# A graph-transformer layer: query features stored by token, key sums on GpSimd, score biases added once, and the key product from rounded halves

## The diff under test

**Query features by token.** `feat` has two slots. SyncE stores the query half of `feat` straight into `q_table`, with one token on a partition. The two transposes of `kv` and ScalarE's `keep_q` are gone.

**Key sums on GpSimd.** `ks_acc` is 128x256 now. After `deviation(t)` GpSimd adds the key half of `feat` of tile t - 3 to it (`key_add`, L617). The products with `real_row` are gone. After the projection one product with `ones` sums `ks_acc` over the partitions, and ScalarE copies it as `key_row`.

**Key product from rounded halves.** ScalarE rounds the key features (`keys_hi`) and the normalized rows (`rows_hi`). VectorE makes the rests (`keys_lo`, L1090, and `rows_lo`, L1095). `kv` is six fp32r products, where it was two f32 ones, and stands behind `turn_over`.

**Score biases.** The bias product L1566 is gone. The sum of both biases is added to `er_all` once, behind the projection.

**Join.** GpSimd multiplies `dq` by `key_row` (`keyed`, L672), three tiles ahead. VectorE reduces that by head, adds 1e-6 (`guarded`), inverts, and scales `dq` in place (`shared`). TensorE only turns `dq` over (`turned_q`, two transposes), and ScalarE copies the result into `qn` (`queried`). `key_sums`, `by_feature` and `widened` are gone.

```diff
@@ SyncE, projection
             def q_store(t, slot):
-                sp.wait_ge(s("pj_qf"), t + 1)
-                sp.dma_start(rows(q_table, t), q_out[:, slot, :]).then_inc(s(f"qf_st{slot}"), 16)
+                sp.wait_ge(s("pj_kf"), t + 1)
+                sp.dma_start(rows(q_table, t), feat[:, slot, 0:2 * P]).then_inc(s(f"qf_st{slot}"), 16)
@@ GpSimd, projection
                 pool.tensor_tensor(ag2[:, slot, 1:2], ag2[:, slot, 1:2], power[:], ALU.pow).then_inc(s("st_inv"), 1)
-            turns(pool, deviation)
+                if later(t, 3):
+                    key_add(t - 3, 1 - slot, P)
+
+            def key_add(t, slot, n):
+                apart(pool, s("pj_kf"), t + 1)
+                if not later(t, 1):
+                    pool.tensor_copy(ks_acc, feat[:, slot, 2 * P:4 * P]).then_inc(s("pj_ks"), 1)
+                    return
+                apart(pool, s("pj_ks"), t)
+                pool.tensor_tensor(ks_acc[0:n, :], ks_acc[0:n, :], feat[0:n, slot, 2 * P:4 * P], ALU.add).then_inc(s("pj_ks"), 1)
+            turns(pool, deviation, peeled=2)
+            for t in range(NT - 3, NT):
+                key_add(t, t % 2, min(P, N - t * P))
@@ GpSimd, join
             LAG = RG + 4
+
+            def keyed(t):
+                j = t % PLACES
+                pool.wait_ge(*past(f"jn_in{j}", 48 * (t // PLACES + 1)))
+                if t >= 2:
+                    pool.wait_ge(s("jn_den"), 4 * t - 6)
+                pool.tensor_tensor(wide[:, t % 2, :], dq[:, j].rearrange("p c n -> p (c n)"), key_row, ALU.mult).then_inc(s("jn_n"), 1)
+            for t in range(3):
+                keyed(t)
             for t in range(NT):
...
                 pool.tensor_tensor(v, v, power[:], ALU.pow).then_inc(s("jn_inv"), 1)
+                if t + 3 < NT:
+                    keyed(t + 3)
@@ ScalarE, projection
-            def keep_q(t, slot, r):
...
+            def keys_hi(t, slot):
+                act.wait_ge(s("pj_kf"), t + 1)
+                wait_past(act, s("pj_kv"), t, 2)
+                act.activation(kf_hi[:, slot, :], feat[:, slot, 2 * P:4 * P], ACT.Copy).then_inc(s("pj_khi"), 1)
+
+            def rows_hi(t, j):
+                act.wait_ge(s("pj_xn"), t + 1)
+                wait_past(act, s("pj_kv"), t, 2)
+                act.activation(xn_hi[:, j % 2, :], xs[:, j, :], ACT.Copy).then_inc(s("pj_rhi"), 1)
...
+            act.activation(key_row, bank[5][:, 0:2 * P], ACT.Copy).then_inc(s("g_out"), 1)
@@ ScalarE, join
+            def queried(t):
+                act.wait_ge(s("jn_b"), t + 1)
                 if t >= 2:
+                    act.wait_ge(s("jn_mm"), t - 1)
+                act.activation(qn[:, t % 2].rearrange("p c t -> p (c t)"), bank[5][:, 0:2 * P], ACT.Copy).then_inc(s("jn_qn"), 1)
             divided(0)
+            queried(0)
+            divided(1)
             for t in range(NT + 2):
                 if t + 1 < NT:
-                    widened(t + 1)
-                if t + 1 < NT:
-                    divided(t + 1)
+                    queried(t + 1)
                 if t >= 2:
                     turned(t - 2)
+                if t + 2 < NT:
+                    divided(t + 2)
@@ VectorE, projection
+            def features(t, slot, r):
                 dve.wait_ge(s("pj_kexp"), t + 1)
-                wait_past(dve, s("pj_kv"), t, 1)
+                wait_past(dve, s("pj_ks"), t, 2)
+                if later(t, 2):
+                    dve.wait_ge(s(f"qf_st{slot}"), r * 16)
+                    dve.wait_ge(s("pj_khi"), t - 1)
+                dve.scalar_tensor_tensor(feat[:, slot, :], bank[4], 0.0, ex_flat, ALU.max, ALU.add).then_inc(s("pj_kf"), 1)
+            def keys_lo(t, slot):
+                dve.wait_ge(s("pj_khi"), t + 1)
+                dve.tensor_tensor(kf_lo[:, slot, :], feat[:, slot, 2 * P:4 * P], kf_hi[:, slot, :].bitcast(F32), ALU.subtract)\
+                    .then_inc(s("pj_klo"), 1)
+            def rows_lo(t, j):
+                dve.wait_ge(s("pj_rhi"), t + 1)
+                dve.tensor_tensor(xn_lo[:, j % 2, :], xs[:, j, :], xn_hi[:, j % 2, :].bitcast(F32), ALU.subtract).then_inc(s("pj_rlo"), 1)
@@ VectorE, turn
+            dve.tensor_tensor(er_all, er_all, blr[:, 2 * H:3 * H].unsqueeze(1).broadcast_to([P, NT, H]), ALU.add).then_inc(s("er_biased"), 1)
+            dve.wait_ge(s("er_biased"), 1)
...
-            for c in range(2):
-                for b in range(4):
-                    r_ = slice(b * HD, (b + 1) * HD)
-                    last = dve.tensor_copy(key_cols[r_, c, 4 * c + b:4 * c + b + 1], ks_acc[r_, c:c + 1])
@@ VectorE, join
                 dve.wait_ge(s("jn_n"), t + 1)
-                dve.tensor_scalar(r_den[:, j, H:2 * H], bank[5][:, 2 * P:2 * P + H], 1e-6, None, ALU.add).then_inc(s("jn_den"), 1)
+                dve.tensor_reduce(r_den[:, j, H:2 * H], wide[:, t % 2, :].rearrange("p (h d) -> p h d", d=HD), AX.X, ALU.add)\
+                    .then_inc(s("jn_den"), 1)
...
             def shared(t):
-                dve.wait_ge(s("jn_b"), t + 1)
-                if t >= 2:
-                    dve.wait_ge(s("jn_mm"), t - 1)
-                dve.tensor_tensor(qn[:, t % 2], dq[:, t % PLACES], bank[5][:, 0:2 * P].rearrange("p (c t) -> p c t", c=2), ALU.mult)\
-                    .then_inc(s("jn_qn"), 1)
+                j = t % PLACES
+                dve.wait_ge(s("jn_den"), 4 * t + 4)
+                by_head = dq[:, j].rearrange("p c (h d) -> p (c h) d", d=HD)
+                dve.tensor_tensor(by_head, by_head, r_den[:, j, H:2 * H].unsqueeze(2).broadcast_to([P, H, HD]), ALU.mult)\
+                    .then_inc(s("jn_qs"), 1)
@@ TensorE, projection
-                pe.matmul(dst, ones[0:1, :], blr[0:1, :], start=True, stop=False)
...
+            def kv(t, slot):
+                pe.wait_ge(s("pj_rlo"), t + 1)
+                pe.wait_ge(s("pj_klo"), t + 1)
                 opened, closed = not later(t, 1), not not_last(t)
                 for c in range(2):
-                    product(key_sum[c], [(kf[:, c * P:(c + 1) * P], xs[:, j, :])], opened, closed)
-                for c in range(2):
-                    last = product(bank[5][:, 2 * P + c:2 * P + c + 1], [(kf[:, c * P:(c + 1) * P], real_row[:, bass.ds(t, 1)])])
+                    cols = slice(c * P, (c + 1) * P)
+                    last = split_product(key_sum[c], [(kf_hi[:, slot, cols], kf_lo[:, slot, cols], xn_hi[:, slot, :], xn_lo[:, slot, :])],
+                                         opened, closed)
                 last.then_inc(s("pj_kv"), 1)
@@ TensorE, turn and join
+            pe.wait_ge(s("pj_ks"), NT)
+            product(bank[5][:, 0:2 * P], [(ones[:], ks_acc)]).then_inc(s("g_mm"), 1)
...
+            def turned_q(t):
+                pe.wait_ge(s("jn_qs"), t + 1)
+                if t:
+                    pe.wait_ge(s("jn_qn"), t)
                 for c in range(2):
-                    last = product(bank[5][:, c * P:(c + 1) * P], [(wide[:, t % 2, c * P:(c + 1) * P], ident[:])])
+                    last = pe.transpose(bank[5][:, c * P:(c + 1) * P], dq[:, t % PLACES, c, :], ident[:])
```

More of the change, by code:

```diff
@@ L54 @@
 GIVE_LAG = 4
+SPLIT_AT = 22600
 HALF = D // 2 + H // 2
@@ L264, in gps_layer @@
             wlr_hl = sb_early("wlr_hl", [P, KC, 2, 2 * H])
+            sb_early("below", [P, SPLIT_AT - (4 * KC * D + 4 * D + KC * 4 * H)])
+            xn_hi, xn_lo = (sb_early(f"xn_{n}", [P, 2, D]) for n in ("hi", "lo"))
+            kf_hi, kf_lo = (sb_early(f"kf_{n}", [P, 2, 2 * P]) for n in ("hi", "lo"))
         w1_hi = [sb(f"w1_hi{c}", [P, X * XF], F32R) for c in range(KC)]
@@ L743, in _ @@
             proj_hi(0, 0)
-            turns(act, proj)
+            turns(act, proj, NT, 4)
             features(NT - 1)
-            keep_q(NT - 1, (NT - 1) % 2, (NT - 1) // 2)
+            keys_hi(NT - 1, (NT - 1) % 2)
             act.wait_ge(s("pj_kv"), NT)
@@ L1068, in proj @@
                 if later(t, 1):
-                    features(t - 1)
+                    features(t - 1, 1 - slot, (r * 2 - 1 if j == 0 else r * 2 if j < 3 else r * 2 + 1))
+                    keys_lo(t - 1, 1 - slot)
                 dve.wait_ge(s("sc_mm"), t + 1)
@@ L1079, in proj @@
                     .then_inc(s("pj_vout"), 1)
-                if later(t, 1):
-                    key_add(t - 1)
+                rows_lo(t, j)
                 if not_last(t):
@@ L1090, in _ @@
             below(NT - 1)
-            features(NT - 1)
-            key_add(NT - 1)
+            features(NT - 1, (NT - 1) % 2, (NT - 1) // 2)
+            keys_lo(NT - 1, (NT - 1) % 2)
             dve.wait_ge(s("sc_out"), NT)
+            dve.tensor_tensor(er_all, er_all, blr[:, 2 * H:3 * H].unsqueeze(1).broadcast_to([P, NT, H]), ALU.add).then_inc(s("er_biased"), 1)
+            dve.wait_ge(s("er_biased"), 1)
             for i in range(3):
@@ L1594, in proj @@
                 scores(t, slot)
-                if later(t, 1):
-                    kv(t - 1, (j - 1) % 4)
                 if not_last(t):
```

(10 more changed lines are left out.)

116 lines of the change are left out of this document (40 added, 76 removed).

## The computation

```python
xn = _layernorm(x)
# graph branch: scores el[src] + er[dst], softmax over the edges of a destination, weighted sum of feat_v[src]
er = einsum('nhf,hf->nh', xn @ W_dst + b_dst, attn_r)
# linear attention, 8 heads, 32 features per head
q_prime = elu(q @ random_matrix) + 1
k_prime = elu(k @ random_matrix) + 1
kv = einsum('bshd,bshf->bhdf', k_prime, v)
z = einsum('bshd,bhdf->bshf', q_prime, kv)
normalizer = einsum('bshd,bhd->bsh', q_prime, k_prime.sum(axis=1))
z = z / (normalizer[..., None] + 1e-06)
x = x + graph(xn) + z @ W_out + b_out
x = x + experts(_layernorm(x))      # top 2 of 8 experts per token
```

## Baseline

| | us |
|---|---|
| median of 3 runs | 2637.53 (2632.41 to 2639.71) |
| the profiled execution: time | 2638.22 |
| the profiled execution: span | 2636.4 |
| busy TensorE, VectorE | 2248.7, 1685.3 |
| busy GpSimd, ScalarE | 1265.3, 1048.8 |

### One profiled run, no edit

How to read it: one execution, slowest core, us unless ns; L and a number is a source line. 1 busy time by engine, 2 the same in 40 slices (tenths; PEclk the granted TensorE clock), 3 DMA queues, 4 the chain that set the end, 5 groups by cost and what they waited for, 6 DMA issues and landing times. The chain is left out here.

```text
span 2636.4 us, 49572 instructions
## 1 busy us (share of the span) xinstructions
PE 2248.7 (85%) x11641; PEld 1672.0 (63%) x11665; DVE 1685.3 (64%) x3935; ACT 1048.8 (40%) x2822; POOL 1265.3 (48%) x1431
## 2 busy tenths in 40 slices
PE   5699999977996398999898898988778775998998
PEld 4577777754664265666666666666456555887887
DVE  4544444437996298998878888887466662443444
ACT  1111111115653165565555555554445432332333
POOL 0000000027775276776666677770146464554554
PEclk9899999987998699999989999999788777999999
DMA  4122222247776276777677777771978544665665
GB/s 152 35 70 70 70 62 69 70 126 224 226 222 177 79 214 193 217 217 196 191 196 205 203 205 214 208 216 53 342 199 210 153 135 128 219 218 170 212 215 180
DMA packets 200299, 445.44 MB, mean 169 GB/s; under 512 B 46086, under 2 KB 72070, under 8 KB 200044
## 3 DMA queue, kind: packets, MB, share of 16 engines
q0 software_dynamic: 94784, 309.82, 40.7%
q1 hardware_dynamic: 95124, 124.23, 15.4%
q10 hardware_dynamic: 10136, 8.39, 1.0%
HBM read 352.33 MB, written 94.70 MB: 170 GB/s over the span
## 5 line engine op out<-in xcount | busy, mean ns | idle before, releaser
L633 POOL DMA_INDIRECT arena<-v_table,idx x832 | 817.6, 983 | 383.7 <-issue 207.6
L1677 PE MATMUL ps<-arena 128*128 128x260 f32 x3328 | 913.8, 413 | 12.4 <-DVE ps L1223 12.0
L1677 PEld LDWEIGHTS ps<-arena 128*128 128x128 f32 x3328 | 608.6, 198 | 143.4 <-issue 55.2
L782 ACT ACTIVATE arena<-ps x832 | 502.7, 604 | 299.4 <-issue 185.0
L1226 DVE TENSOR_TENSOR arena<-arena,ps 128x512 f32<-128x512 f32 x832 | 555.5, 669 | 0.0
L1510 PE MATMUL ps<-ident,arena 128*128 128x128 f32 x1170 | 198.8, 283 | 63.9 <-DMA arena<-tab,e_idx 34.7
L605 POOL TENSOR_SCALAR ag<-ag 128x1 f32<-128x1 f32 x49 | 10.8, 221 | 487.1 <-DVE ag L1032 487.0
L1505 PE MATMUL ps<-arena 128*128 128x24 bf16 (+4 forms) x1602 | 233.6, 271 | 6.8 <-DVE key_cols L1120 3.0
L1477 DVE TENSOR_TENSOR xt_lo<-ps,xt_hi 128x512 fp32r<-128x512 f32 x112 | 77.5, 692 | 243.1 <-ACT xt_hi L875 243.1
L1139 DVE TENSOR_SCALAR arena<-ps,p_no 128x512 bf16<-128x512 f32 x208 | 154.9, 745 | 118.8 <-PE ps L1505 118.4
L773 ACT ACTIVATE arena<-arena 128x24 bf16 x832 | 179.6, 216 | 101.2 <-issue 91.4
(11 more groups left out here) (276 smaller groups left out, 3816.3 us busy)
## 6 DMA issues: line engine op xcount, KB each, us to landing
arena<-in_x SPq DMA_DIRECT2D x98, 256.0 KB, 2.9
tab<-arena SPq DMA_DIRECT2D x98, 256.0 KB, 4.9
arena<-v_table,idx POOLq DMA_INDIRECT x832
v_table<-arena SPq DMA_DIRECT2D x49, 260.0 KB, 2.9
agg<-arena SPq DMA_DIRECT2D x49, 260.0 KB
arena<-agg SPq DMA_DIRECT2D x49, 260.0 KB, 4.2
q_table<-arena SPq DMA_DIRECT2D x49, 128.0 KB, 2.8
dq<-q_table SPq DMA_DIRECT2D x49, 128.0 KB, 4.1
```

The source lines that it names most:

```text
L633: pool.indirect_dma_start(vg[:, v * U + i, :], None, v_table, bass.IndirectOffsetOnAxis(ap=idx[:, j, i:i + 1], axis=0))\
L782: act.activation(halves(fin[:, bass.ds(room, DH)], HALF), halves(ps[:, bass.ds(room, 2 * D)], D)[:, :, 0:HALF], ACT.Copy).then_inc(s("act_ ...
L1677: return pe.matmul(sums[h], hot[:, i // V, i % V, :], vg[:, b * U + i, h * HALF:(h + 1) * HALF], start=False, stop=(i == U - 1), skip_grou ...
```

## Timing with the edit

The kernel now needs 2.2% less time.

| | before | after |
|---|---|---|
| median (range) | 2635.38 us (2632.41 to 2639.71, 4 runs) | 2579.57 us (2571.32 to 2581.77, 4 runs) |
| ratio to before | | 0.9775, 95% interval 0.9752 to 0.9798 |
| profiled execution: time, span | 2638.22, 2636.4 | 2579.25, 2577.4 |
| busy TensorE, VectorE | 2248.7, 1685.3 | 2147.3, 1767.0 |
| busy GpSimd, ScalarE | 1265.3, 1048.8 | 1319.7, 1079.7 |

The forecast was 2577.8. The total is right, but two of its terms are far off. The differences are taken within the two profiled executions.

The account below looks back on a forecast made before the run. TensorE's own instructions were taken to bound the projection; in the join GpSimd takes TensorE's place in quiet tiles. 2638.2 - 62.4 (projection) - 3 (turn) + 5 (join) = 2577.8 us; own range 2568 to 2588, with rivals 2560 to 2608.

Parts of the forecast that it names:

- the cover is 0.35 us, thin: Projection: `keys_lo` opens `kv` at about 3.75, TensorE comes at 4.1; each microsecond over the cover costs 49.
- the port rival: Projection: `key_add` starts first and blocks `keys_lo`, `kv` opens 0.25 to 0.3 late, +15, 2593 us; chance 0.25.
- The projection, sums: Projection: 2.66 us of TensorE work removed, 1.36 added, net -1.30 per tile, period 8.35, -62.4 over 48.
- GpSimd's product: GpSimd's 128x256 instruction, `key_add` or `keyed`, taken as 0.6 us, hidden by idle time in the projection.
- the slower rival: GpSimd's two-input instruction takes 1.5 us, delaying `kv` and the join's tiles: +24, 2662 us; chance 0.03.
- The turn: Behind the projection: score split runs beside the last `kv`, key-sum copies go; -3 us, from -5 to 0.
- The start of the join: `keyed(0)` waits for the clearing, ending near 1860; first `mixed_in` at 1868 instead of 1864.15; +3, 0 to +6.
- The body of the join: Join: GpSimd sets quiet tiles at 4.7 against 4.52, +4; with `route` turns -5 and weight splits +3.
- the join pays more: Join: `keyed` and the power meet VectorE's sums, 0.5 us more in each of 49 tiles, 2603 us; chance 0.12.
- The rival that the join gets cheaper: Join: GpSimd's additions overlap, quiet tiles fall under 4.52, 0.25 less in 40 tiles, 2563 us; chance 0.08.
- The turns with `route`: Join: in seven turns TensorE stands behind VectorE and `key_sums` leaves the path, 7 x 0.70 = -5.
- The weight splits' +3: Join: in eight turns with a weight split VectorE is full and gets 0.4 more each, +3.

Follow-up runs that it names:

- e1: Changed kernel with GpSimd's `key_add` made to wait for VectorE's `keys_lo` of the same tile: 2566.20 us, 0.9739 of the kernel before.
- e4: Changed kernel with the join's first three `keyed` products ahead of GpSimd's wait for the clearing of `token_of`: 2567.19 us, 0.975 of the kernel before.
- e6: Changed kernel with two more f32 products of 8 columns per join tile on TensorE, into columns nothing reads: 2590.38 us, 0.982 of the kernel before.
- e3: Changed kernel with the bias product back in each tile's scores and the one addition behind the projection removed: 2581.64 us, 0.9807 of the kernel before.
- e2: Changed kernel with the key product as f32 again, without the rounded halves: 2572.26 us, 0.9776 of the kernel before.

## Looking back

### Why the prediction was right, and where it was not

**The total** (2577.8 against 2579.6) is right by luck: two errors cancel. Neither was small: +12.6 in the projection and -18.5 in the join, with +6 in the edges between them.

**The projection, cover.** The failed step is the choice between "the cover is 0.35 us, thin" and the port rival. The rival was worked out with the right instructions, order and price (0.25 to 0.3 late, +15; measured 0.354, 17 in e1), but given 0.25 because "none shows VectorE delayed". What the rows did show was one direction of the conflict, GpSimd's power at 0.86 instead of 0.57. That should have spoken for the other direction as well, since on the prediction's own count `key_add` was free to start at 3.26 and `keys_lo` at 3.31. The Trainium skill (SBUF — State Buffer, Who interferes with whom) states it as a lock where the first to start blocks the other whole. The trace agrees for VectorE, but for 0.14 us: `keys_lo` starts at 308.57, GpSimd ends at 309.11, and 309.11 + 0.43 = 309.54 would be a full block, against a measured end of 309.40. For GpSimd it agrees to the same amount: the sum L1392 ends at 2060.32, the power beside it would end at 2060.32 + 0.57 = 2060.89, and it ended at 2060.75.

**The projection, sums.** Where the wait is gone (e1), the period is 8.244: a saving of 1.40, not 1.30. The six products take 1.46, not 1.36 (the first stands 0.30 ahead of the second). Against that, the eight score products take 0.81 without the bias product in front of them, in e1 as in the changed kernel, instead of 0.92. These two cancel. The 0.1 that the saving is larger lies in the two one-column products. The prediction took for their end the row at 306.52, which is a weight load. TensorE's first transpose behind them starts later, so they took 0.36 and not 0.25:

```profile
306.63 0.64 PE L1510 MATMUL ps<-ident,arena 128*128 128x128 f32 x4
```

**GpSimd's product** was taken as 0.6: 0.62 to 0.64 for `keyed` where VectorE does not hold it (0.815 in the mean of all 49), 0.73 for `key_add`. Right in size, and the slower rival at 1.5 is out. The estimate of 0.56 plus a start, from the figure of the Trainium skill (GPSIMD Engine Reference, Performance versus the Vector engine), agrees with both.

**The turn**: -4.2 for -3. The copy of `key_sum` starts 6.67 us after the last `below` (517.50), where it was 9.49: -2.8. The score split begins before the last `kv` does, but is longer, and its last three instructions still stand between the end of `kv` and the copy:

```profile
513.92 0.56 DVE L1133 TENSOR_TENSOR arena<-arena 128x392 f32<-128x392 f32 x1
...
515.36 0.42 PE L1544 MATMUL ps<-xn_hi,kf_lo 128*128 128x512 f32 x1
...
517.50 0.69 DVE L1143 COPY arena<-ps 128x512 f32<-128x512 f32 x1
```

The other 1.4 lies behind the copy, where the eight copies of key sums are gone: from the first diagonal copy to the product behind it 1.66 us, where it was 2.92.

**The start of the join**: the mechanism held, its size did not: +6.5 for +3, since the clearing took 10.7 us from its issue (1803.88 to 1814.60). The prediction's rate gave 4 us, and its date of 1860 allowed 8. The 8 us from there to the first `mixed_in` were right. e4 shows that the whole of it can be avoided.

**The body of the join** is the step that failed most. I priced a quiet tile as 3.91 + 0.6 + 0.2 = 4.7. Measured is 4.40: the product adds 0.62, no 0.2 between instructions comes with it, and the start of the power follows the start of L680 after 0.36 where it was 0.50, and 3.91 + 0.62 - 0.14 = 4.39. The quiet intervals at 3.85 to 3.92 were in no term of the sum. They stand ahead of the first scatter, or behind a longer turn of VectorE in which GpSimd got ahead; there GpSimd does not bind, and ten of them together give -7.5.

The larger miss is the clock. The prediction knew the stage's 0.80, and used it only against the change ("the join pays more"). What it left at nothing is that a TensorE off the path also takes its slow tiles off the path: -15.2 in the five intervals above. e6, which gives TensorE load back, has two such intervals again. No run restores the old loop of TensorE and VectorE, so how much each part of the change gave there is not separated. The rival that the join gets cheaper had quiet tiles under 4.52, but not this, and dropped it "against: the loads and stores"; loads bind three intervals of the first ten (VectorE waits 1.66, 3.27 and 3.23 for them). The turns with `route` gave 2.3 in six for the 5 in seven of the forecast. The weight splits' +3 did come: the five intervals with a split and no routing turn went from 30.1 to 34.3 us, +4.3.

**The biases and the halves**: I credited 0.42 and 1.72 - 1.36 to the projection as if TensorE's own time were the bound throughout. e3 and e2 show that in the changed kernel the one gave 0.10 and the other -0.12, because the end of `keys_lo` had become the bound at that point.

### What to carry to other kernels

When a change takes work from the engine at the bound, ask which point of the period becomes fixed by someone else; from there on further savings on that engine are worth nothing (here 0.42 us became 0.10, and the rounded halves became a loss). When GpSimd gets an instruction of more than a few columns, look for the VectorE instruction that may start beside it, and see who waits for that one: a wait of GpSimd for the instruction of VectorE that matters gave some 12 us here at no cost. Price a stage by classes of its tiles, with the busy time of every engine in each class, and not by one quiet tile. One of the classes is the tiles at the lower granted clock: there an engine with idle time costs little (here 0 to 0.9 us a tile), and one on the path costs far more (1.7 to 4.3).

### What the hardware showed that was not expected

- A VectorE instruction that starts while GpSimd's 128x256 product or sum runs is held for what is left of it, less 0.12 to 0.14 us. One that started 0.04 us ahead of the product was not held (0.17). Of 0.54 left, 256 columns were held 0.40 (0.83 for 0.43); of 0.57, 8 columns were held 0.45 (0.61 for 0.16); of 0.37, 512 columns 0.23 (0.92 for 0.69, e1).
- The conflict also runs the other way: GpSimd's one-column power takes 0.57 in the earlier trace rows and 0.87 where it starts behind VectorE's sum of two tiles of 512 columns in memory. Of the 0.44 left of the sum it was held 0.30, again 0.14 less.
- Moving one GpSimd product of 0.62 us to VectorE, which was busy without a gap, made the period shorter (3.85 and 4.40 to 3.79 us). VectorE's own product takes 0.41, and it got back the 0.45 that L1367 had been held, or the 0.99 that it had waited for GpSimd.
- At a granted clock of 0.50 the four f32 products of a join tile take 3.62 us, at full clock 1.88. With TensorE off the path such a tile took 4.41 to 5.28 us instead of 4.40; with TensorE on it, 6.2 to 8.8 instead of 4.52.
- An f32 product of 512 columns takes 0.86 us, and three rounded ones in its place 0.73 (1.46 for six), at a granted clock of 0.99.
